# Start of an eight-core Trainium2 kernel: the exponential's table, the rounding of the first chunks, and the zero products

**Profiler page.** How to read it: one execution, slowest core, us unless ns; L and a number is a source line. 1 busy time by engine, 2 the same in 40 slices (tenths; PEclk the granted TensorE clock), 3 DMA queues, 4 the chain that set the end, 5 groups by cost and what they waited for, 6 DMA issues and landing times.

```text
span 609.3 us, 9120 instructions; the slowest of 8 cores (605.9 to 609.3 us)
## 1 busy us (share of the span) xinstructions
PE 590.8 (97%) x2649; PEld 266.1 (44%) x2703; DVE 421.9 (69%) x689; ACT 202.2 (33%) x375; POOL 381.9 (63%) x341
## 2 busy tenths in 40 slices
PE   5999999999999999999999999999999999999995
PEld 1444444444444444444444444444444444444442
DVE  2468323477788777777777777777777678876775
ACT  1234834447853322332232223222320015300243
POOL 9100899400093288999999999999516495604950
PEclk7988999999999999999999999999999999999999
DMA  8999471599930110422422413324424749983433
GB/s 143 155 169 235 154 234 34 169 279 324 232 85 2 69 40 32 164 93 73 165 86 80 165 47 118 116 84 158 146 104 126 254 147 306 318 266 136 175 138 140
DMA packets 45106, 90.79 MB, mean 149 GB/s; under 512 B 19328, under 2 KB 26496, under 8 KB 41728
## 3 DMA queue, kind: packets, MB, share of 16 engines
q1 hardware_dynamic: 36752, 59.52, 31.0%
q0 software_dynamic: 8160, 30.41, 19.3%
q10 hardware_dynamic: 144, 0.26, 0.1%
HBM read 60.82 MB, written 23.59 MB: 139 GB/s over the span
## 4 chain that ended last, share of the span: by engine, by line
PE 94%; DMA 3%; issue 1%; DVE 1%; POOL 0%; ACT 0%; DVEq 0%; ACTq 0%; POOLq 0%
PE P L597 47%; PE P L886 24%; PE P L321 9%; PE P L484 9%; PE P L366 5%; DMA proj<-projT 3%; PE P L399 1%; POOL xf L80 0%; POOL proj L80 0%; PE P L288 0%; PE P L290 0%; ACT junk L781 0%; DVE zh L829 0%; DVE wbuf L652 0%; DVE ebuf L616 0%
## 5 line engine op out<-in xcount | busy, mean ns | idle before, releaser
L597 PE MATMUL P<-x1t,ring 128*128 128x512 bf16 x753 | 180.1, 379 | 1.2 <-DVE ebuf L616 0.4
L210 POOL TENSOR_TENSOR ring<-ring 128x512 bf16<-128x512 bf16 x120 | 135.3, 1160 | 13.1 <-DMA ring<-wgu 9.6
L597 PE MATMUL P<-xsum,ring 128*128 128x512 bf16 x564 | 138.7, 379 | 0.6
L597 PEld LDWEIGHTS P<-x1t,ring 128*128 128x128 bf16 x768 | 75.0, 98 | 91.5 <-issue 1.6
L210 POOL TENSOR_TENSOR stage<-stage 128x512 bf16<-128x512 bf16 x60 | 68.1, 1170 | 46.1 <-DMA stage<-wd 44.2
L597 PEld LDWEIGHTS P<-xsum,ring 128*128 128x128 bf16 x576 | 56.4, 98 | 68.0 <-issue 0.4
L886 PE MATMUL P<-tbuf,hact 128*128 128x512 bf16 x376 | 83.3, 379 | 0.4
L321 PE MATMUL P<-xf,proj 128*128 128x512 bf16 x250 | 63.3, 413 | 6.0 <-ACT lnst L180 5.5
L886 PE MATMUL P<-tbuf,sbuf 128*128 128x512 bf16 x282 | 62.5, 379 | 0.3
L612 ACT ACTIVATE ebuf<-P 128x512 f32<-128x512 f32 x48 | 28.2, 588 | 101.4 <-PE P L597 101.4
L632 ACT ACTIVATE hact<-P 128x512 bf16<-128x512 f32 x48 | 28.5, 597 | 91.7 <-PE P L597 68.2
(11 more groups left out here) (94 smaller groups left out, 683.9 us busy)
## 6 DMA issues: line engine op xcount, KB each, us to landing
tbuf<-t_hbm SPq DMA_DIRECT2D x14, 1536.0 KB, 8.6
ring<-wgu POOLq DMA_DIRECT2D x12, 1024.0 KB, 5.3
xtok_sb<-xtok SPq DMA_DIRECT2D x16, 512.0 KB, 5.5
t_hbm<-stage SPq DMA_DIRECT2D x8, 896.0 KB, 4.4
stage<-wd POOLq DMA_DIRECT2D x12, 512.0 KB, 3.6
x_hbm<-x1k SPq DMA_DIRECT2D x16, 256.0 KB, 3.8
xres<-x_hbm SPq DMA_DIRECT2D x16, 256.0 KB, 6.5
out<-zd SPq DMA_DIRECT2D x8, 512.0 KB, 6.2
```

Of the source, the lines that this page charges most:

```text
L210: out[o] = (p.mark(eng, lambda e: e.tensor_tensor(d, a, b, op), *toks, *behind),)
L597: fn = lambda e, dk=dk, lhsT=lhsT, rhs=rhs: e.matmul(bank(b), lhsT, rhs, start=(start and dk == 0), stop=(stop and dk == 3), skip_group_ch ...
```

**Starting point.**

- time, median of 3 runs: 609.4 us (609.28 to 609.42)
- profiled execution, time: 610.9 us
- its span, slowest core (6): 609.3 us
- spans of the 8 cores: 605.9 to 609.3 us
- granted TensorE clock, mean by core: 0.982 to 0.991
- TensorE busy: 590.8 us, 97% of the span
- VectorE, ScalarE, GpSimd busy: 421.9, 202.2, 381.9 us

**Computes.**

```python
def rfs(xw, ab, AB, gs):
    dot = einsum('...d,rd->...r', xw, ab[:, None] * gs)
    corr = (0.5 * sum(xw * xw, -1))[..., None] * (ab * ab)
    return 1 / sqrt(1024) * AB * exp(dot - corr)
attn = rfs(x, xis, exp(xis), proj) @ rfs(iw, xis, exp(xis), proj).T
x = layernorm(x + attn)
h = silu(x @ (wg/127).T) * (x @ (wu/127).T)
x = layernorm(x + h @ (wd/127).T)
```

**Patch.** The small exponential on ScalarE (of a zeroed 128x8 tile, read by nothing later) is put ahead of ScalarE's other work. The first chunk of proj is rounded by VectorE, behind the first chunk of x, and no longer by ScalarE. The zero products become 14 ahead of dk 0 (8 before), none ahead of dk 2 (2), 2 ahead of dk 4 (4) and 4 ahead of dk 6 (9): 20 in all, where there were 23.

```diff
+    p.mark("scalar", lambda e: e.activation(lnst[:, 8:16], lnst[:, 0:8], AF.Exp), t_zero)
...
-    ld_pj[0, 0] = p.mark("scalar", lambda e: e.activation(proj[:, 0:1024], raw[:, 1024:2048], AF.Copy), fp[1])
+    ld_pj[0, 0] = p.mark("vector", lambda e: e.tensor_copy(proj[:, 0:1024], raw[:, 1024:2048]), fp[1])
...
-    p.mark("scalar", lambda e: e.activation(lnst[:, 8:16], lnst[:, 0:8], AF.Exp), t_zero)
...
-    IDLE = {0: 8, 2: 2, 4: 4, 6: 9}
+    IDLE = {0: 14, 4: 2, 6: 4}
```

**Effect.** About level: a run takes 0.21% more time than it did.

The kernel became slower: the ratio of the time after to the time before is 1.0021, with a 95% interval of 1.0013 to 1.0029. The medians of all executions are 610.93 us after and 609.70 us before, 1.23 us apart.

A forecast was written before the change was run, and what follows sets the result against it. The prediction took loads to set the pace: the 1.6 us earlier start mostly becomes waiting, fewer zero products could give up to a microsecond; sum 0 to -1 us, likeliest -0.3, so 609.1 us, between 607.3 and 610.8 us.

The forecast's parts named there:

- the first products would start about 1.6 us earlier: At dk 0 and 1: with the table load off the path and rounding on VectorE, products start near 9.5 us.
- this would not reach the end: At dk 6: the last proj chunk is on its way until 21.99 us, so little of the 1.6 us reaches the end.
- dk 0 and 1 would run at the higher clock: At dk 0 and 1: fourteen zero products shorten the first pause, so the clock is probably higher, hidden by the loads.
- from there on the work is the same: From dk 6 on: it should still start near 22.1 us, with unchanged work behind it.
- the time won would turn into waiting ahead of dk 6: Ahead of dk 2, 4 and 6: the 1.6 us of earlier start turn into waiting.
- its sum of 0 to -1 us: Whole kernel: predicted change in time of 0 to -1 us, likeliest -0.3 us.
- The nine zero products: Ahead of dk 6: they ended at 21.97 us, so they delayed nothing visible on the core read.
- the strongest way to the other side: Ahead of dk 6: a TensorE pause halves the clock, costing 2 us, 611.4 us; slower in all had chance 0.21.
- The gain on cores with early chunks: Ahead of dk 6: five fewer zero products, about 0.23 us each, could give back up to a microsecond.
- The clock of 0.81: In 32 to 34 us: granted clock 0.81; a milder throttle from 29 us on could give up to 2 us.

**Why the prediction was wrong.**

The main cause: the change runs four zero products ahead of the last chunk (dk 6) where nine ran before. On a core whose last chunk comes late, TensorE then pauses, 2.27 us on the slowest core of the trace after, its granted clock falls from 1.00 to 0.50 (1.2 GHz), and the eight products of dk 6 take 3.47 us instead of 1.89 us. That core is the slowest of the eight and sets the time: the kernel went from 609.70 to 610.93 us, ratio 1.0021 (1.0013 to 1.0029). With the nine zero products put back at this one place, and all the rest of the change kept, the ratio was 1.0002 (0.9994 to 1.0011). What a fall costs shows in one execution with the new counts and the old rounding: two cores started dk 6 at 22.09 and 22.04 us, the clock fell there on the first alone (a later fall, told below, is on both), and their spans were 609.1 and 607.7 us. The Trainium skill, page "TensorE: Matmul & The Clock Gate", section "HAM oscillation — how this bites in real kernels", describes waits for a DMA between short groups of products that send the clock to half, so that the next group starts at the lower rate; the trace agrees in kind, with a granted clock of 0.50 in 22 to 24 us behind a pause of 2.27 us, which is shorter than the waits described there.

Point by point:

- That the first products would start about 1.6 us earlier was right. On core 6 they started at 9.47 us after and 11.12 us before, where 9.5 was forecast; on core 1 1.64 us earlier.
- That this would not reach the end was right. With the earlier table load and the rounding on VectorE, and the old counts of zero products, the ratio was 1.0003 (0.9995 to 1.0012). The last chunk of proj sets the start of dk 6: 21.64 us after and 21.92 us before on core 1.
- That dk 0 and 1 would run at the higher clock was right on seven of eight cores (1.89 us; before, 3.42 to 3.57 us on all). The fall moved to dk 2, which took 2.83 to 3.39 us on five cores, hidden behind the loads.
- The step that failed comes behind the start of dk 6. That start was forecast near 22.1 us (22.28 us on core 6 after, so right), "and from there on the work is the same". The prediction saw that the time won would turn into waiting ahead of dk 6, but put the price of that wait at nothing in its sum of 0 to -1 us. The same eight products cost 1.58 us more when the clock has fallen ahead of them. The nine zero products were put down as delaying nothing, and possibly worth a microsecond if there were fewer; with them in place the clock stayed up until the load came in.
- The forecast named the fall of the clock as the strongest way to the other side, priced at 2 us and 611.4 us. The mechanism was right and the price near, 1.58 us at dk 6; its chance was set too low, 0.21 for slower in all, from the reading of one core. The time is that of the slowest of eight cores, so one fall on a late core is enough. In the change's first trace the clock fell at dk 6 on two cores of eight, and 15 of its 17 executions were over 610.5 us; none of 40 of the kernel before was (its traced one, of 610.9 us, is not among them).
- The gain on cores with early chunks, up to a microsecond by the forecast, does not show in the spans. The fastest core of an execution had a median of 604.4 us with the change and 604.2 us in the 40 executions of the kernel before; the 605.9 us of the trace before belongs to its execution at a clock of 0.81.
- The clock of 0.81, from about 30 us in the trace before, was taken for a trait of the kernel that the change might soften. In the first 80 us of the seven other traces, two of the change and five of its variants, it does not appear on any core. It belonged to that one execution, of 610.9 us, which was above the median.

What stays open: the length of the pause alone doesn't settle whether the clock falls. In all traces, pauses of 2.13 to 3.57 us ahead of dk 6 were followed by a fall in seven of twelve cases; one of 3.02 us was not. In the 32 core records with nine or more zero products ahead of dk 6, the longest pause was 1.93 us and none was followed by a fall. With the new counts and the old rounding on ScalarE the ratio was 1.0007 (0.9998 to 1.0016). The earlier start may make the fall more frequent, but this kernel and the one with nine put back ran on another chip than the repeat of the change (1.0039), so the chip may have a part in it; what ties them is not shown.

**What to carry to other kernels.**

Work that TensorE does only to stay busy ahead of a late load is to be priced by what the products behind it would cost at half the clock, not by whether it delays them. Nine zero products of about 0.23 us, done just before the chunk arrived, cost nothing on the late cores and spared them the 1.58 us at dk 6. On eight cores read the latest core, and the pause that each core would have there, before shortening such a filling; a start made earlier in front of a load that stays where it is only lengthens the pause.

**What the runs showed of the hardware.**

The same pause can end either way. Later in the kernel TensorE waits 2.02 us for the row of norms (line 293) on every core of the trace after; behind it thirteen products took 4.65 us on core 1 and 2.97 us on core 4. The busy time by stretch of core 1 (columns as above):

```profile
68.00:72.00 4.00, 1.98 (x10) 0.76 (x9) 0.40 (x1) 3.50 (x3) 3.44 (x4) 1.00 0.49 171
72.00:76.00 4.00, 4.00 (x13) 1.47 (x11) 2.46 (x4) 3.04 (x4) 3.29 (x4) 0.58 0.17 58
```

and of core 4:

```profile
68.00:72.00 4.00, 1.98 (x10) 0.71 (x8) 1.09 (x2) 3.05 (x4) 3.41 (x4) 1.00 0.37 129
72.00:76.00 4.00, 3.87 (x19) 1.59 (x18) 1.77 (x3) 2.79 (x4) 3.61 (x4) 1.00 0.29 100
```

The busy time of TensorE in 68 to 72 us is the same, 1.98 us, and the clock behind it is 0.58 on one core and 1.00 on the other. This wait is in the kernel before as well and costs a core 1.68 us when the clock falls; a core that has both falls is the slowest one in each of the three traces that have such a core. The change does not make this later fall more frequent: it is on four of eight cores in both traces of the change, on five with the old counts put back, and on four with nine zero products put back at dk 6, so it does not explain the loss.

The granted clock of 0.81 came and went in one execution. The busy time by stretch of core 6 before:

```profile
40.00:44.00 4.00, 4.00 (x17) 1.67 (x16) 3.34 (x6) 3.36 (x5) 0.00 (x0) 0.81 1.08 176
...
68.00:72.00 4.00, 3.95 (x20) 1.81 (x19) 0.00 (x0) 4.00 (x4) 3.67 (x4) 1.00 0.55 189
```

The Trainium skill, page "TensorE: Matmul & The Clock Gate", section "Seeing it yourself", speaks of a peak-current limiter that takes a whole die to this level when several of its cores run dense products, and that holds while the load lasts. The trace before agrees in part: in 38 to 42 us cores 4 to 7 all stood at 0.81 while cores 0 to 3 were at 1.00. It did not hold while the load lasted: on core 6 the level was back at 1.00 at 68 to 72 us with TensorE busy 3.95 of 4.00 us, and the other traces do not have it in their first 80 us though all eight cores run the same products.
